# A graph attention layer's fused last stage: paired slots added on VectorE, three heads weighed on ScalarE, weights in PSUM, transposes between the matmuls

### Which function is being tuned?

```python
def _layernorm(x, axis=-1, eps=1e-5):
    m = jnp.mean(x, axis=axis, keepdims=True)
    v = jnp.var(x, axis=axis, keepdims=True)
    return (x - m) / jnp.sqrt(v + eps)
...
seq = (x @ W_seq).reshape(N, H, DH)
score1 = jnp.einsum('nhd,d->hn', seq, a1)
score2 = jnp.einsum('nhd,d->hn', seq, a2)
scores = score1[:, :, None] + score2[:, None, :]
scores = jax.nn.leaky_relu(scores, negative_slope=ALPHA)
scores = scores + (1.0 - adj)[None, :, :] * MASK_VAL
attn = jax.nn.softmax(scores, axis=-1)
hidden = jnp.einsum('hij,jhd->ihd', attn, seq).reshape(N, D_IN)
hidden = hidden @ W_out + b_out
return jax.nn.elu(hidden)
...
x = _layernorm(x + _L0_gnn_ref(x, adj, ...), axis=-1)
```

### Which lines change?

It acts on the fused stage alone. Of tiles with more than four slots, a quarter of the slots (rounded down) become pairs: VectorE adds the two weighed slots of a pair in place, and TensorE transposes the sum, so that 271 slots become 217 units. VectorE weighs the first 13 heads of each slot; ScalarE weighs the other three, one activation of 64 columns for each head, from a copy of their weights in SBUF (`act_weight`). The softmax weights lie in PSUM. TensorE's eight transposes of a unit no longer follow one another: after each comes a share of the products of the tile before. ScalarE's other work of a tile is laid among its weighings. Left out below are the declarations of semaphores, VectorE's call of `weigh_and_add` in the place of `weigh`, and `slot_turned` renamed in `high`.

```diff
@@ -904,6 +904,22 @@
                         cp.then_inc(pair_copied, 1)
 
 
+def units(k):
+
+
+    pairs = k // 4 if k > 4 else 0
+    order = [(0,)]
+    for s in range(1, k):
+        j, second = (s - 1) // 2, (s - 1) % 2
+        if j >= pairs:
+            order.append((s,))
+            if s == 2 * pairs + 1 and pairs:
+                order.append((s - 2, s - 1))
+        elif not second and j:
+            order.append((s - 2, s - 1))
+    return order
+
+
 def gather_and_finish(nc, x, stage, w_hi, w_lo, b_out, seq_d, rec_d, out, identf, N, D, NT, KT, ROW):
 
 
@@ -915,6 +931,15 @@
     COUNT = [CAPS[T] for T in TILES]
     BASE = [sum(COUNT[:i]) for i in range(NT)]
     PER = KT * 3
+    DVE_HEADS = 13
+    UNITS = [units(k) for k in COUNT]
+    FIRST_UNIT = [sum(len(u) for u in UNITS[:i]) for i in range(NT)]
+    TURNED_AT = {BASE[i] + s: FIRST_UNIT[i] + j + 1 for i in range(NT) for j, u in enumerate(UNITS[i]) for s in u}
+    PAIRS_DONE = {}
+    for i in range(NT):
+        for u in UNITS[i]:
+            if len(u) > 1:
+                PAIRS_DONE[i, u] = len(PAIRS_DONE) + 1
     Z_SCALE = 1.0 / (W_LIFT * H_LIFT)
 
     def ring(i, s):
@@ -944,7 +969,7 @@
         masked = sb("masked", [P, NT, SLOTS], F32)
         offset = sb("offset", [P, 2, MOST, HEADS], F32)
         score = sb("score", [P, 2, MOST, HEADS], F32)
-        weight = sb("weight", [P, 2, MOST, HEADS], F32)
+        act_weight = sb("act_weight", [P, 2, MOST, HEADS - DVE_HEADS], F32)
         row_max = sb("row_max", [P, 2, HEADS], F32)
         row_sum = sb("row_sum", [P, 2, HEADS], F32)
         hT_hi = sb("hT_hi", [P, 2, KT, P], F16)
@@ -968,6 +993,8 @@
         second = sb("second", [2, 1], F32)
         lift = sb("lift", [2, P], F16)
 
+        weight_ps = ps("weight_ps", [P, 2, 512], F32)
+        weight = weight_ps[:, :, 0:MOST * HEADS].rearrange("p b (k h) -> p b k h", h=HEADS)
         accT = ps("accT", [P, 2, KT, P], F32)
         z_ps = ps("z_ps", [P, CH, 512], F32)
 
...
@@ -1021,7 +1050,7 @@
                     if n < RING:
                         pool.wait_ge(ring_clear, n + 1)
                     else:
-                        pool.wait_ge(slot_turned, n - RING + 1)
+                        pool.wait_ge(unit_turned, TURNED_AT[n - RING])
                     pool.indirect_dma_start(near[:, ring(i, s), :], None, seq_d,
                                             bass.IndirectOffsetOnAxis(ap=rec[:, TILES[i], s:s + 1].bitcast(U32), axis=0),
                                             bounds_check=2 * N - 1, oob_is_err=False).then_inc(near_in[ring(i, s)], 16)
@@ -1099,19 +1128,33 @@
                 w, sm = weight[:, par, 0:K, :], row_sum[:, par, :]
                 dve.wait_ge(exp_ready, i + 1)
                 dve.tensor_reduce(sm, w.rearrange("p k h -> p h k"), AX.X, ALU.add).then_inc(weight_ready, 1)
-                dve.wait_ge(weight_ready, 3 * i + 1)
+                dve.wait_ge(weight_ready, 4 * i + 1)
                 dve.reciprocal(sm, sm).then_inc(weight_ready, 1)
-                dve.wait_ge(weight_ready, 3 * i + 2)
-                dve.tensor_tensor(w, w, sm.rearrange("p (o h) -> p o h", o=1).broadcast_to([P, K, HEADS]),
+                dve.wait_ge(weight_ready, 4 * i + 2)
+                if i >= 2:
+                    dve.wait_ge(act_weighted, BASE[i - 1])
+                dve.tensor_tensor(act_weight[:, par, 0:K, :], w[:, :, DVE_HEADS:HEADS],
+                                  sm[:, DVE_HEADS:HEADS].rearrange("p (o h) -> p o h", o=1
+                                                                   ).broadcast_to([P, K, HEADS - DVE_HEADS]),
                                   ALU.mult).then_inc(weight_ready, 1)
+                dve.tensor_tensor(w[:, :, 0:DVE_HEADS], w[:, :, 0:DVE_HEADS],
+                                  sm[:, 0:DVE_HEADS].rearrange("p (o h) -> p o h", o=1).broadcast_to([P, K, DVE_HEADS]),
+                                  ALU.mult).then_inc(weight_ready, 1)
 
             def weigh(i, s):
-                rows = near[:, ring(i, s), 0:D].rearrange("p (h d) -> p h d", h=HEADS)
+                rows = near[:, ring(i, s), 0:DVE_HEADS * DH].rearrange("p (h d) -> p h d", h=DVE_HEADS)
                 if s == 0:
-                    dve.wait_ge(weight_ready, 3 * i + 3)
+                    dve.wait_ge(weight_ready, 4 * i + 4)
                 dve.tensor_tensor(rows, rows,
-                                  weight[:, i % 2, s, :].rearrange("p (h o) -> p h o", o=1).broadcast_to([P, HEADS, DH]),
+                                  weight[:, i % 2, s, 0:DVE_HEADS].rearrange("p (h o) -> p h o", o=1
+                                                                            ).broadcast_to([P, DVE_HEADS, DH]),
                                   ALU.mult).then_inc(weighted, 1)
+
+            def add_pair(i, u):
+                a, b = (near[:, ring(i, s), 0:D] for s in u)
+                dve.wait_ge(weighted, BASE[i] + u[1] + 1)
+                dve.wait_ge(act_weighted, BASE[i] + u[1] + 1)
+                dve.tensor_tensor(a, a, b, ALU.add).then_inc(pair_added, 1)
 
             def low(i):
                 par = i % 2
@@ -1164,6 +1207,12 @@
             weights(0)
             for i in range(NT):
                 K = COUNT[i]
+
+                def weigh_and_add(s):
+                    weigh(i, s)
+                    if (s - 2, s - 1) in UNITS[i]:
+                        add_pair(i, (s - 2, s - 1))
+
                 weigh(i, 0)
                 if i >= 1:
                     low(i - 1)
...
@@ -1202,16 +1251,22 @@
 
         @block.tensor
         def _(pe):
-            def turn(i, s):
-                par, n = i % 2, BASE[i] + s
-                if s == 0 and i >= 2:
+            def turn(i, u, between):
+                par, s = i % 2, u[0]
+                if u == UNITS[i][0] and i >= 2:
                     pe.wait_ge(hT_low, i - 1)
-                pe.wait_ge(weighted, n + 1)
+                if len(u) > 1:
+                    pe.wait_ge(pair_added, PAIRS_DONE[i, u])
+                else:
+                    pe.wait_ge(weighted, BASE[i] + s + 1)
+                    pe.wait_ge(act_weighted, BASE[i] + s + 1)
                 for c in range(KT):
                     mm = pe.matmul(accT[:, par, c, :], near[:, ring(i, s), c * P:(c + 1) * P], identf[:, :],
-                                   start=(s == 0 and c % 4 == 0), stop=(s == COUNT[i] - 1), is_transpose=True,
+                                   start=(u == UNITS[i][0] and c % 4 == 0), stop=(u == UNITS[i][-1]), is_transpose=True,
                                    skip_group_check=True)
-                mm.then_inc(slot_turned, 1)
+                    if c == KT - 1:
+                        mm.then_inc(unit_turned, 1)
+                    between(c)
 
             def project(i, first, last):
 
@@ -1237,11 +1292,14 @@
 
             ALL = CH * PER
             for i in range(NT):
-                K = COUNT[i]
-                for s in range(K):
-                    turn(i, s)
-                    if i >= 1:
-                        project(i - 1, ALL * s // K, ALL * (s + 1) // K)
+                steps = KT * len(UNITS[i])
+                for j, u in enumerate(UNITS[i]):
+                    def between(c):
+                        m = KT * j + c
+                        if i >= 1:
+                            project(i - 1, ALL * m // steps, ALL * (m + 1) // steps)
+
+                    turn(i, u, between)
             project(NT - 1, 0, ALL)
 
         @block.scalar
...
@@ -1268,6 +1326,14 @@
                     act.wait_ge(y_step, 4 * (i - 2) + 2)
                 act.activation(e[:, par, c * 512:(c + 1) * 512], z_ps[:, c, :], ACT.Exp, scale=Z_SCALE).then_inc(z_read, 1)
                 act.activation(pos[:, par, c * 512:(c + 1) * 512], z_ps[:, c, :], ACT.Relu, scale=Z_SCALE).then_inc(z_read, 1)
+
+            def weigh(i, s):
+                if s == 0:
+                    act.wait_ge(weight_ready, 4 * i + 3)
+                for h in range(DVE_HEADS, HEADS):
+                    part = near[:, ring(i, s), h * DH:(h + 1) * DH]
+                    m = act.activation(part, part, ACT.Copy, scale=act_weight[:, i % 2, s, h - DVE_HEADS:h - DVE_HEADS + 1])
+                m.then_inc(act_weighted, 1)
 
             def finish(i):
                 q, yi = i % 4, y[:, i % STAGE, :]
@@ -1286,16 +1352,19 @@
             for r in range(10, RING):
                 clear(r)
             for i in range(NT):
-                if i >= 1:
-                    high(i - 1)
-                if i >= 2:
-                    read(i - 2, 1)
-                if i >= 4:
-                    finish(i - 4)
-                if i >= 1:
-                    read(i - 1, 0)
-                if i + 1 < NT:
-                    exponent(i + 1)
+                K = COUNT[i]
+                for s in range(K):
+                    if s == K - 1 and i + 1 < NT:
+                        exponent(i + 1)
+                    weigh(i, s)
```

(20 more changed lines are left out.)

### What does the profiler show before the change?

One profiled execution on the slowest core, in us unless ns is written; L12 is line 12 of the kernel. 1 busy time (PEld: TensorE's weight loads), 2 busy tenths in 40 slices (PEclk: granted clock), 3 DMA queues, 4 the chain that ended last, 5 costly groups with the idle time before them and its releaser, 6 DMA issues.

```text
span 1233.1 us, 17613 instructions
## 1 busy us (share of the span) xinstructions
PE 1061.9 (86%) x6888; PEld 708.7 (57%) x6888; DVE 917.3 (74%) x1387; ACT 377.9 (31%) x443; POOL 842.4 (68%) x474
## 2 busy tenths in 40 slices
PE   3999998999989418917999999999999999988692
PEld 1566665666656208915566666666666665655461
DVE  6977757777786059716889888988888889977762
ACT  4155645656641120034222222221212121111121
POOL 7939969999952700036578888888888888887501
PEclk9999998999999758968999999999999999999897
DMA  8458988999999583548577888888888889888501
GB/s 342 154 202 314 355 353 328 323 330 342 330 309 297 169 269 112 173 122 267 162 237 258 292 280 267 286 279 282 299 277 310 286 289 299 292 283 265 158 18 68
DMA packets 100899, 316.93 MB, mean 257 GB/s; under 512 B 11063, under 2 KB 44855, under 8 KB 96724
## 3 DMA queue, kind: packets, MB, share of 16 engines
q0 software_dynamic: 49376, 171.59, 42.3%
q1 hardware_dynamic: 41652, 110.45, 26.7%
q10 hardware_dynamic: 9792, 33.82, 7.1%
HBM read 271.52 MB, written 51.97 MB: 262 GB/s over the span
## 4 chain that ended last, share of the span: by engine, by line
PE 28%; DVE 14%; issue 7%; ACT 2%; DMA 2%; POOL 1%; DVEq 1%; SPq 0%; POOLq 0%
PE z_ps L1233 16%; PE accT L1211 12%; DVE near L1112 8%; DVE stage L1126 2%; DVE stage L1131 2%; DMA near<-seq_scratch,rec 2%; ACT hT_hi L1262 1%; PE z_ps L1227 1%; ACT near L1250 1%; DVEq L1138 1%; DVE stats L1137 1%; DMA b_two<-in_L_gnn_b_out_dram 1%; POOL near L1025 0%; POOL out_dram L1042 0%; DVE mv L1139 0%
## 5 line engine op out<-in xcount | busy, mean ns | idle before, releaser
L1025 POOL DMA_INDIRECT near<-seq_scratch,rec x271 | 378.3, 1396 | 104.3 <-issue 70.8
L1211 PE MATMUL accT<-identf,near 128*128 128x128 f32 x2168 | 287.0, 276 | 68.1 <-DVE near L1112 66.5
L1211 PEld LDWEIGHTS accT<-identf,near 128*128 128x128 f32 x2168 | 249.9, 142 | 139.3 <-DVE near L1112 100.0
L1112 DVE TENSOR_TENSOR near<-near,weight 128x1024 f32<-128x1024 f32 x271 | 322.7, 1218 | 1.1
L253 POOL TENSOR_TENSOR adj_in<-adj_in,number 128x4096 f32<-128x4096 f32 x32 | 283.2, 8894 | 31.4 <-DMA adj_in<-in_adj_dram 31.3
L529 PE MATMUL seq_ps<-w_hi,xT_hi 128*128 128x352 f16 (+1 forms) x736 | 230.3, 321 | 7.3 <-DVE w_lo L329 7.0
L529 PE MATMUL seq_ps<-w_lo,xT_hi 128*128 128x352 f16 (+1 forms) x736 | 230.1, 321 | 0.0
L1233 PE MATMUL z_ps<-w_out_hi,hT_hi 128*128 128x512 f16 x512 | 195.4, 382 | 0.0
L1233 PE MATMUL z_ps<-w_out_lo,hT_hi 128*128 128x512 f16 x512 | 194.7, 380 | 0.0
L356 DVE MAX8 cand<-adj_in 128x8 f32<-128x1024 f32 x128 | 147.3, 1213 | 19.6 <-POOL adj_in L253 19.1
L532 PE MATMUL seq_ps<-w_hi,xT_lo 128*128 128x352 f16 (+1 forms) x736 | 156.8, 320 | 0.0
(11 more groups left out here) (185 smaller groups left out, 1097.1 us busy)
## 6 DMA issues: line engine op xcount, KB each, us to landing
adj_in<-in_adj_dram SPq DMA_DIRECT2D x32, 2048.0 KB, 10.3
seq_scratch<-blank SPq DMA_DIRECT2D x32, 520.0 KB
xin<-in_x_dram ACTq DMA_DIRECT2D x32, 512.0 KB, 10.0
values<-seq_scratch SPq DMA_DIRECT2D x4, 4096.0 KB, 15.0
seq_scratch<-seq ACTq DMA_DIRECT2D x28, 520.0 KB, 8.8
near<-seq_scratch,rec POOLq DMA_INDIRECT x271, 5.9
stage<-in_L_gnn_W_seq_dram SPq DMA_DIRECT2D x8, 512.0 KB, 10.7
stage<-in_L_gnn_W_out_dram SPq DMA_DIRECT2D x1, 4096.0 KB, 24.8
```

Source lines behind the costliest of these rows:

```text
L1025: pool.indirect_dma_start(near[:, ring(i, s), :], None, seq_d, bass.IndirectOffsetOnAxis(ap=rec[:, TILES[i], s:s + 1].bitcast(U32), axis=0 ...
L1112: dve.tensor_tensor(rows, rows, weight[:, i % 2, s, :].rearrange("p (h o) -> p h o", o=1).broadcast_to([P, HEADS, DH]), ALU.mult).then_inc ...
L1211: mm = pe.matmul(accT[:, par, c, :], near[:, ring(i, s), c * P:(c + 1) * P], identf[:, :], start=(s == 0 and c % 4 == 0), stop=(s == COUNT ...
```

### How fast was the old version?

| what | value |
|---|---|
| median of 3 runs | 1232.8 us (1230.38 to 1232.82) |
| the profiled execution: its time, its span | 1235.18 us, 1233.1 us |
| TensorE matmul (PE) busy, whole span | 1061.9 us (86%) |
| TensorE weight load (PEld) | 708.7 us (57%) |
| VectorE (DVE) | 917.3 us (74%) |
| ScalarE (ACT) | 377.9 us (31%) |
| GpSimd (POOL) | 842.4 us (68%) |
| L1211, transposes into accT, PE | x2168, 287.0 us, 276 ns mean |
| L1112, weighing on DVE | x271, 322.7 us, 1218 ns mean |
| L1025, gathers on POOL | x271, 378.3 us, 1396 ns mean |

### What was expected?

VectorE, TensorE and GpSimd were taken to share the last stage's limit. VectorE's 14 us more, some 45 us of hT_hi waits gone and a few microseconds back on gathers gave about -35 us: 1196 us, range 1165 to 1228.

### What happened to the run time?

Run time went up by 14.7%.

The changed kernel takes 1412.8 us (1406.6 to 1415.2), against 1231.6 us for the kernel before on the same chip: a ratio of 1.147, 95% interval 1.142 to 1.152, or 181 us more. The profiled execution took 1414.8 us with a span of 1413.1 us. All of it is lost in the fused stage.

A forecast was written before the change was run, and what follows sets the result against it.

The forecast's parts named there:

- The step that failed: In the fused stage, some 45 of VectorE's 59.5 us of waits on hT_hi would go.
- 48 us less to do: TensorE in the fused stage loses 54 units of eight transposes, each 0.88 us, so 48 us go.
- The sum itself: Fused stage: VectorE +14 us, some 45 us of hT_hi waits gone, a few microseconds back on gathers: about -35 us.
- a tenth: GpSimd and DMA have only a tenth to spare, so VectorE gives a few microseconds back waiting for gathers.
- The costs of the work: VectorE: weighings 54 us off, 54 additions 62 us, 32 small multiplications 6 us; ScalarE: 813 short activations, at most 260 us, overlapped.
- a short activation: ScalarE's 144-element activation takes 0.32 us, so 813 short ones take at most 260 us, in a mostly idle engine.
- hide their weight loads: TensorE's transposes standing singly between 512-column products may also hide their weight loads; no size given.
- The strongest other way: ScalarE's queue holds weighings behind reads awaiting TensorE: 2.5 us in 32 tiles, 80 us, ending near 1270 us; slower overall 0.12.

### Why was the prediction wrong?

The forecast was 1196 us, 35 us faster; it became 181 us slower, far outside the range of 1165 to 1228.

- **Main cause.** The addition of a pair makes TensorE's second unit of a tile wait for VectorE: in its fixed order stand the low half (hT_lo) of the tile before, three weighings, two ELU steps and the addition, which ends 7.4 us after the low half began, where the kernel before needed one weighing. TensorE stops some 4.5 us in a tile of eight slots, runs 4.5 us at half clock afterwards, ends the tile that much later, and VectorE's next low half waits for that end. TensorE's waits for additions sum to 100 us. Tiles of five to seven slots have slot 3 second, and TensorE stops there 2.5 to 3.3 us for the same work without the addition. Without the pairs the kernel took 1300.4 us, 112 us less; with all additions kept and the first pair and ScalarE's first weighings moved ahead of the two halves of the tile before, 1305.5 us, 107 us less.
- **The step that failed** is the sum's largest term: that 45 of the 59.5 us in which VectorE waited for hT_hi would go, because TensorE had 48 us less to do. These waits became 169.0 us. When TensorE ends a tile depends on when its inputs come as well as on how much it has to do, and the forecast reckoned only with the work. It left out when VectorE's fixed program hands each unit over, though the diff changed exactly that. The wait itself does not measure the loss: without the pairs it is 178.1 us, in a kernel 112 us faster. TensorE still ended its tiles late there, and VectorE had less to do meanwhile (478.6 us busy in the stage against 532.7 before).
- **The sum itself** was off by a little: 14 us more on VectorE, 45 us of waits gone and a few back for gathers come to about 28 us saved, not 35. GpSimd, busy 164.6 of 200 us, had nearly a fifth to spare and not a tenth. VectorE's waits for gathers rose by 17 us, from 27.0 to 44.2. None of this explains 181 us.
- **The costs of the work were right and counted for little.** Four weighings of 1.155 us each were to become 0.2 us shorter: the mean went from 1218 to 1014 ns. An addition was put at about 1.15 us and takes 1.14 (914.33 to the next start at 915.47); a short activation was put at no more than 0.32 us, and the record shows 340 ns, or 0.24 us for each in a row (nine in 2.25 us). VectorE's busy time in the stage rose by 10 us (532.7 to 542.6), where 14 had been reckoned.
- **Single transposes hide nothing.** The forecast thought that standing singly between products they might also hide their weight loads. A transpose cost 0.110 us in the group of eight (0.88 us for eight) and 0.109 us between products (0.325 for the two, 0.216 for a product). What was lost is cover: products that had run while ScalarE made hT_hi are now used up before it. Transposes put together again saved 45 us with the pairs in place (one run) and 30 us in the kernel without pairs and with all heads on VectorE. TensorE's direct waits for hT_hi explain 20 us of either; how the rest arises is not shown.
- **The strongest other way**, that ScalarE's one queue holds weighings behind reads that wait for TensorE, was real, but not the main cause: all heads back on VectorE saved 22 us with the pairs in place (one run), and 42 us (1300.4 to 1258.3 us) without them, where TensorE's largest wait left was for ScalarE's weighings (34.3 us). The same queue also held back the exponent of the next tile's softmax: VectorE's wait for it, absent before, came to 44.6 us, 41.1 in the changed order and 1.6 without pairs. In a tile of eight slots VectorE then waited some 5 us more for hT_hi, so little of it can have counted there; what it cost elsewhere is not shown.
- **The weights in PSUM** and the new places of ScalarE's other work together cost nothing. With pairs, ScalarE's heads and single transposes all undone, the kernel with these two left took 1228.2 us, 0.996 times the kernel before (0.994 to 0.998).

What stays open: in the run with the changed order the places of VectorE's and ScalarE's work were moved together, and how much each gave was not parted. That with no weighing on ScalarE at all the changed kernel still took 1390.3 us suggests that VectorE's order gave most of it.

### What carries over to other kernels?

Where engines hand tiles round in a ring (VectorE to TensorE to ScalarE and back to VectorE), price a change along the ring: from the event that ends one tile, list what must run in program order until the next engine's second piece of work exists, and only then count busy time saved. Work taken from the engine that is late is worth nothing if its input now comes later, and interleaving more finely can use up the work that had covered a wait. When a change makes the limiting engines less busy and the kernel slower, look for two engines whose largest waits name each other; then undo one part, since the size of a wait does not say what it costs.

### What did the runs show of the hardware?

- **A stop costs twice.** After a stop of 4.5 us TensorE's granted clock was 0.50 for 4.5 us, and after one of 2.0 us in the kernel without pairs 0.55 over the next 3.6 us. The Trainium skill's page "TensorE: Matmul & The Clock Gate", section "What's actually happening", says that the clock is gated to half by how busy the array has lately been; the trace agrees, with 0.64 us a step instead of 0.325.
- **A gather's issue on GpSimd depends on where VectorE's operands lie.** In the changed kernel a gather takes 0.99 us beside a weighing with weights in PSUM, and 1.86 us beside an addition with both operands in SBUF:

```profile
901.76 0.99 POOL L1054 DMA_INDIRECT near<-seq_scratch,rec  x1 [0.30 <-issue]
...
902.07 1.02 DVE L1148 TENSOR_TENSOR near<-near,weight_ps 128x832 f32<-128x832 f32 x1
...
919.25 1.22 DVE L1157 TENSOR_TENSOR near<-near 128x1024 f32<-128x1024 f32 x1
...
919.50 1.86 POOL L1054 DMA_INDIRECT near<-seq_scratch,rec  x1 [0.30 <-issue]
```

  With PSUM weights and the other parts undone the 271 gathers took 1016 ns on average, against 1396 before. The Trainium skill's page "SBUF — State Buffer", section "Who interferes with whom", has VectorE's second SBUF input contend with a GpSimd instruction that reads SBUF; the trace agrees. The same section infers that descriptor generation isn't held up by such a VectorE instruction; the gather's instruction as a whole, which also reads its indices from SBUF, was, and the trace doesn't show which part of it. With 103 us less spent in gathers the kernel gained only 0.4%: GpSimd was not what bound it.
